# Eight fused layers: the order of copy and Gelu, a sum's bank and exponential's table at the edges of stages

## The chip, the cores and the metric

The kernel runs on the 8 cores of one Trainium2 chip. Each core takes 8 of the 64 batches through all layers by itself; no data passes between cores. The time is that of the slowest core, in microseconds (us) on the device, and a run's time is the whole execution; the span in a profile runs from the first to the last recorded instruction of a core.

## The reference

Four pairs of a cross attention and a feed-forward layer work on x (64, 128, 128) with a context of 77 rows per batch:

```python
x = x + L0_xattn(layernorm(x), ctx)   # 16 heads of 8
x = x + L0_ffn(layernorm(x))          # Gelu, router, 8 experts, top 2
x = x + L1_xattn(layernorm(x), ctx, mask)
x = x + L1_ffn(layernorm(x))          # silu, 8 experts, top 2
x = x + L2_xattn(layernorm(x), ctx)   # tanh of q and k, a null key
x = x + L2_ffn(layernorm(x))          # below
x = x + L3_xattn(ctx, mask, layernorm(x))   # keys from ctx and x
x = x + L3_ffn(layernorm(x))          # 4-bit quantised
```
The layer with the mixture, L2_ffn, for each token:
```python
up_s = einsum('th,seh->tse', xt, shared_up)
shared = einsum('tse,she->th', gelu(up_s), shared_down)
probs = softmax(xt @ router_w.T)
topk_p, topk_i = top_k(probs, 4)
gate = zeros_like(probs).at[rows, topk_i].add(topk_p)
act = gelu(einsum('th,reh->tre', xt, routed_up)) * gate[:, :, None]
return shared + einsum('tre,rhe->th', act, routed_down)
```

## The kernel before, in words

Each layer is a phase (0 to 7: attention, experts, attention, experts, tanh attention, mixture, attention, quantised). All of a core's x lies in SBUF (`x_all`, 128 x 8 x 128, fp32), and each weight is loaded whole, ahead of its phase. A phase handles its batch b in a fixed number of steps. It has two lists of pieces, heads (the work that fills its pipeline for batches 0 and 1) and steps. `order_of_steps` (L1852) writes one list for all engines: the heads of the next phase are laid between the last steps of the phase before it, except the last `LATE` of them, which follow these steps. `emit` goes through this list on each engine: TensorE (PE), ScalarE (ACT), VectorE (DVE) and GpSimd (POOL) each run their part of each piece in that order, and meet by semaphores only. So an instruction that waits holds all that its engine has behind it.

PSUM's eight banks pass from phase to phase: `released` says which semaphore frees a bank, and `take` waits for it at the bank's first use in the next phase. In the mixture, banks 0 to 2 hold the first product, 3 and 4 the transposes of the hidden rows, 6 the sum y over the second product, 7 x^T and the router's logits. In the last attention, banks 6 and 7 are those of its projections (`banks`), the first users being x^T (bank 7), k (bank 6) and q (bank 7).

Parts that the change touches:

- **Start of the kernel.** POOL clears w1_gate and wg1 (L2006, L2007), fills rows of w7_raw (L2011) and the two v4 tiles with ones (L2013, the null value's tile of the tanh attention), waits for the constants, then enters `emit`, where `gpsimd_head` of the first attention clears q_t and v (L668, L669) ahead of the first `norm_rstd` (L64, L66; a power of -0.5 gives 1/sqrt). DVE makes moments (L56, L58), then the normalised xn (L72). TensorE waits for the constants and the context (L2021, L2022), then turns xn (L208), projects k (L210), q (L220) and v (L223) and makes the scores (L252). ACT copies x^T (L390) and adds q's bias (L398); DVE copies k (L480) and v with its bias (L489), finds the maximum (L628), subtracts it (L639); ACT takes the exponential (L467). SP issues the loads one after the other, waits for `ones_in`, issues the two loads of the null value, and then waits for the end of phase 2 to load w6.
- **Tanh attention (phase 4) to mixture (phase 5).** The mixture has 8 heads and `LATE` 2, so its heads 0 to 5 stand ahead of the tanh attention's steps 13 to 18. On ACT `hidden(0)` (L1366 and L1367, the two Gelus of batch 0) is in head 4, ahead of step 17, whose `ot` copy (L852) feeds the out projection (L757) of the last batch, in step 18. DVE adds it to x (L901, L903). On TensorE heads 2 and 5 turn xn of batches 0 and 1 (L1293), 3 and 6 make the logits (`route`, L1297), 4 the first product (`product_up`, L1307); step 0 turns batch 2 and then makes the first product of batch 1. On DVE `router.shift` (L981, L983) feeds POOL's `exponential` (L987, a power of e), `probabilities` and `choose` (L997 to L1021) make the gates, `gate` (L1412) scales the hidden rows. There is one xn, one set of moments and one rstd for all.
- **Mixture to last attention (phase 6).** `turn_h` (L1320) turns the hidden rows, ACT copies them (L1375), `product_down` (L1330) sums over the experts in y, DVE adds y to x (`add_out`, L1416), and the next sum waits for that. The attention has 10 heads and `LATE` 6: its heads 0 to 3 (the two layer norms of batch 0, then `norm_begin` of batch 1 on DVE and the transpose L208 on TensorE) stand ahead of the mixture's steps 29 to 32, the projections k (L216) and q (L220) behind. Its exponential (L463) is the first function of its table after the Gelus.

No table load is written in the code: one is put in front of the first function that is not in the loaded set (`ACT_TABLE_LOAD`, with the line of that function).

## Time and profile before

| what | value |
|---|---|
| median of 3 runs | 797.75 us |
| profiled execution | 796.74 us, span of core 4 795.2 us |
| spans of cores 0 to 7 | 785.1, 785.9, 786.9, 791.0, 795.2, 792.9, 791.2, 789.6 us |
| busy: TensorE, VectorE, ScalarE, GpSimd | 90%, 61%, 48%, 17% of the span |
| weight loads of TensorE | 76%, beside its matmuls |
| DMA | 16.72 MB, most of it in the first tenth |

The table is one core's execution: a matmul row's busy time says that TensorE is occupied, not that it runs at its peak, and its granted clock is given by stretches (1.00 is 2.4 GHz, 0.50 is 1.2 GHz). In a row of the timeline the number in brackets is how long the engine stood idle before it, and behind the arrow what ended that.

### The profile page before, as it was taken

Reading aid. Unit: us, or ns where it says so; the run is one execution under the profiler, and the core shown is the slowest. Engines: PE = TensorE matmul, PEld = TensorE weight load, DVE = VectorE, ACT = ScalarE, POOL = GpSimd, SP = SyncE. Lnnn points to the kernel's source line nnn. Section 1 sums busy time; section 2 is a strip of 40 time slices with the busy share of each in tenths; the row PEclk is TensorE's granted clock in tenths of the full one; section 3 lists DMA queues with packets and bytes.
Section 4 is the critical chain, followed back from the end, with each engine's and each line's share of the span. In section 5 each row is a group of like instructions: output and inputs, shape, how many; then the busy total and the mean of one; then the engine's idle time right before and its main releaser. Section 6 shows DMA issues by size and latency. Waiting matters only on the chain.

```text
span 795.2 us, 18390 instructions; the slowest of 8 cores (785.1 to 795.2 us)
## 1 busy us (share of the span) xinstructions
PE 714.1 (90%) x5769; PEld 601.6 (76%) x5769; DVE 483.0 (61%) x1381; ACT 384.8 (48%) x982; POOL 132.9 (17%) x218
## 2 busy tenths in 40 slices
PE   4998999999999799999999996997999999999754
PEld 2776999877887799998888784775877767776632
DVE  2898467698888576764343434762445656765544
ACT  2676333265665422224334332544777767766510
POOL 3210242200000122111000004641002111201110
PEclk9999799999999999999999998999999999999885
DMA  6940000000000020000000000000000000000000
GB/s 162 317 175 2 2 1 2 2 1 1 2 1 2 2 107 2 3 1 2 1 2 1 2 1 2 1 1 2 1 2 2 1 2 8 2 1 8 1 8 7
DMA packets 4373, 16.72 MB, mean 21 GB/s; under 512 B 684, under 2 KB 3309, under 8 KB 3514
## 3 DMA queue, kind: packets, MB, share of 16 engines
q1 hardware_dynamic: 4138, 15.48, 6.1%
q8 instruction: 51, 0.84, 0.4%
q14 instruction: 40, 0.33, 0.1%
q10 hardware_dynamic: 144, 0.08, 0.0%
HBM read 15.03 MB, written 0.52 MB: 20 GB/s over the span
## 4 chain that ended last, share of the span: by engine, by line
PE 68%; issue 11%; DVE 11%; ACT 5%; POOL 3%; DVEq 1%; DMA 0%; ACTq 0%; POOLq 0%
PE banks L1096 8%; PE banks L294 5%; PE banks L1108 4%; PE banks L773 4%; PE banks L234 4%; PE banks L816 3%; PE banks L216 3%; PE banks L223 3%; PE banks L272 2%; PE banks L220 2%; PE banks L317 2%; PE banks L1307 2%; PE banks L793 2%; PE banks L757 2%; PE banks L252 2%
## 5 line engine op out<-in xcount | busy, mean ns | idle before, releaser
L1096 PE MATMUL banks<-part_xn_t,w 128*128 128x128 f32 x768 | 103.7, 279 | 0.3 <-DVE part_h L1195 0.3
L1096 PEld LDWEIGHTS banks<-part_xn_t,w 128*128 128x128 f32 x768 | 95.3, 195 | 1.2 <-issue 1.2
L64 POOL TENSOR_SCALAR rstd<-moments 128x1 f32<-128x1 f32 x64 | 12.2, 190 | 467.1 <-DVE moments L58 466.8
L1108 PE MATMUL banks<-w,part_h 128*128 128x128 f32 x512 | 74.7, 279 | 0.1
L294 PE MATMUL banks<-constants,part_probs 128*77 128x128 f32 (+1 forms) x512 | 74.6, 282 | 0.2 <-issue 0.2
L294 PEld LDWEIGHTS banks<-constants,part_probs 128*77 128x77 f32 (+1 forms) x512 | 62.1, 151 | 9.8 <-issue 8.0
L1108 PEld LDWEIGHTS banks<-w,part_h 128*128 128x128 f32 x512 | 64.8, 192 | 1.0 <-issue 0.2
L628 DVE TENSOR_REDUCE part_peak<-banks 128x4 f32<-128x820 f32 (+1 forms) x48 | 44.8, 933 | 30.5 <-PE banks L272 26.1
L987 POOL TENSOR_TENSOR r_ex<-constants,r_shifted 128x8 f32<-128x8 f32 (+1 forms) x24 | 50.0, 2082 | 77.7 <-DVE r_shifted L983 77.7
L1208 DVE SCALAR_TENSOR_TENSOR x_all<-banks,part_gates,x_all 128x128 f32<-128x128 f32 x128 | 44.4, 347 | 21.7 <-PE banks L1108 16.5
L463 ACT ACTIVATE part_probs<-banks,part_minus_peak 128x205 f32<-128x205 f32 x128 | 53.3, 433 | 3.4 <-DVE part_minus_peak L637 3.4
L1159 ACT ACTIVATE part_silu<-banks 128x256 f32<-128x256 f32 x64 | 24.5, 382 | 52.4 <-PE banks L1096 46.1
L434 ACT ACTIVATE part_probs_t<-banks 77x512 f32<-77x512 f32 x64 | 37.9, 592 | 21.7 <-PE banks L294 21.5
L542 DVE TENSOR_TENSOR part_probs<-part_probs,part_recip 128x820 f32<-128x820 f32 (+1 forms) x48 | 45.1, 939 | 3.4
L440 ACT ACTIVATE part_probs_t<-banks 77x512 f32<-77x512 f32 (+1 forms) x64 | 37.9, 593 | 8.7 <-PE banks L294 8.7
L66 POOL TENSOR_TENSOR rstd<-rstd,constants 128x1 f32<-128x1 f32 x64 | 37.2, 581 | 10.1 <-POOL rstd L64 0.9
L816 PEld LDWEIGHTS banks<-v,part_probs_t 78*128 78x128 f32 x256 | 32.2, 192 | 7.4 <-issue 7.4
L272 PE MATMUL banks<-part_k_t,part_q_t 64*128 64x205 f32 x256 | 32.5, 373 | 0.0
L816 PE MATMUL banks<-v,part_probs_t 78*128 78x65 f32 x256 | 32.2, 269 | 0.0
L539 DVE RECIPROCAL part_recip<-part_total 128x8 f32<-128x8 f32 (+1 forms) x64 | 12.0, 187 | 33.2 <-ACT part_probs L463 31.1
L321 PE MATMUL banks<-part_probs_t,part_v 77*64 77x128 f32 x256 | 28.8, 293 | 3.5 <-ACT part_probs_t L440 3.4
L450 ACT ACTIVATE w<-banks 128x256 f32<-128x256 f32 x32 | 12.3, 383 | 38.6 <-PE banks L322 38.6
(238 smaller groups left out, 1576.5 us busy)
## 6 DMA issues: line engine op xcount, KB each, us to landing
w<-in_w SPq DMA_DIRECT2D x1, 3076.0 KB, 25.8
w<-in_w SPq DMA_DIRECT2D x1, 2064.0 KB, 15.9
w<-in_w SPq DMA_DIRECT2D x1, 2060.0 KB, 15.3
w<-in_w SPq DMA_DIRECT2D x1, 2049.5 KB, 30.2
w<-in_w SPq DMA_DIRECT2D x1, 2049.0 KB, 9.0
w<-in_w SPq DMA_DIRECT2D x1, 1160.0 KB, 32.4
x_all<-in_x SPq DMA_DIRECT2D x4, 128.0 KB, 11.3
out_x<-x_all SPq DMA_DIRECT2D x4, 128.0 KB, 1.7
```

Of the source, the lines that this page charges most:

```text
L272: last = nc.tensor.matmul(score[:, r, c * NK:(c + 1) * NK], q_t[par][rows, ch * S:(ch + 1) * S], k_t[par][rows, ch * NK:(ch + 1) * NK], st ...
L294: last = nc.tensor.transpose(pt[part][0:height, j * 128:(j + 1) * 128], p[:, r, keys], k.ident)
L434: nc.scalar.activation(probs_t[0:C, 0, :], pt[0][0:C, :], ACT.Copy).then_inc(t0_free, 1)
L440: nc.scalar.activation(probs_t[0:height, 1, :], pt[1][0:height, :], ACT.Copy).then_inc(t1_free, 1)
L463: last = nc.scalar.activation(p[:, r, c * NK:(c + 1) * NK], score[:, r, c * NK:(c + 1) * NK], ACT.Exp, bias=minus_peak[:, h:h + 1], scale= ...
L542: nc.vector.tensor_tensor(p, p, recip[0][:, :].rearrange("p (r s) -> p r s", r=2).unsqueeze(3).to_broadcast([S, 2, SL, NK]), ALU.mult).the ...
L628: nc.vector.tensor_reduce(peak[:, :].rearrange("p (r s) -> p r s", r=2), heads_of(raw, NK), AX, ALU.max).then_inc(peak_done, 1)
L816: last = nc.tensor.matmul(pv[:, r, c * VD:(c + 1) * VD], probs_t[gg][:, r, c * S:(c + 1) * S], v[vp][:, gg * HG + 2 * c + r, :], start=Tru ...
L987: self.nc.gpsimd.tensor_tensor(self.ex, self.k.euler[:, 0:1].to_broadcast([128, self.e]), self.shifted, ALU.pow).then_inc(self.r.ex_ready, 1)
L1096: last = nc.tensor.matmul(up[n % UPS][:, j * 128:(j + 1) * 128], w_in[:, col:col + 128], xn_t[b % 2][:, :], start=True, stop=True)
L1108: last = nc.tensor.matmul(down[m % 2][:, i * 128:(i + 1) * 128], h[m % 4][:, (2 * i + c) * 128:(2 * i + c + 1) * 128], w_out[:, (u * PER + ...
L1208: nc.vector.scalar_tensor_tensor(out=row, in0=down[m % 2][:, i * 128:(i + 1) * 128], scalar=gates[bb % 2][:, e:e + 1], in1=row, op0=ALU.mu ...
```

## The change

- First attention: ACT computes a one-column exponential of q_t[0] into `exp_first` before anything else, once the first memset is done; TensorE waits for the context only at the first k projection; POOL waits for the constants only after its memsets, and fills the v4 tiles in its steps 1 and 2.
- Mixture: the Gelus of batch 0 go from head 4 to head 6, behind the tanh attention's last steps; in step 0 the first product of batch 1 stands ahead of the transpose of batch 2; the moments and 1/sqrt of batch 2 are taken in head 5, and xn of batch 2 in head 6, ahead of shift(1); y lies in bank 5.
- Last attention: its head 3 and all later ones stand behind the mixture's last step (`LATE` 7), and a one-column exponential stands on ACT at head 3.

```diff
--- before.py
+++ after.py
@@ -153,6 +153,7 @@
     minus_peak = sb("minus_peak", [S, HG]) if FUSED else None
     recip = [sb(f"recip{i}", [S, HEADS if layer == 0 else HG]) for i in range(2 if layer == 0 else 1)]
     ybias = sb("ybias", [128, 128]) if layer == 1 else None
+    exp_first = sb("exp_first", [128, 1]) if layer != 1 else None
     score = k.psum[:, 0:2, :]
     pt = [k.psum[:, 2 + i, :] for i in range(2)]
     pv = k.psum[:, 4, :]
@@ -207,6 +208,8 @@
             nc.tensor.wait_ge(k.norm.xn_ready, x0 + b + 1)
             last = nc.tensor.transpose(bank[:, 0:128], (xn2 if layer == 3 else k.norm.xn)[:, :], k.ident)
         elif name == "k" and layer == 0:
+            if b == 0:
+                nc.tensor.wait_ge(k.ctx_loaded, 16)
             last = nc.tensor.matmul(bank[:, 0:C], wk, ctx_in, start=True, stop=True)
         elif name == "k":
             m = 4 if layer == 1 else 2
@@ -413,8 +416,15 @@
         last.then_inc(w_free[i % 2], 1)
 
     def scalar_head(act, j):
+        if layer == 0 and j == 0:
+
+            act.wait_ge(zeroed, 1)
+            nc.scalar.activation(exp_first[:, :], q_t[0][:, 0:1], ACT.Exp)
         if j == 0:
             act.wait_ge(k.loaded[phase], k.loads[phase])
+        if layer == 3 and j == LN + 1:
+
+            nc.scalar.activation(exp_first[:, :], k.ident[:, 0:1], ACT.Exp)
         if j >= LN + 1:
             i = AHEAD[j - LN - 1]
             evacuate_act(0, i, before(-1, i))
@@ -667,6 +677,7 @@
             for i in range(2):
                 nc.gpsimd.memset(q_t[i][:, :], 0.0).then_inc(zeroed, 1)
                 nc.gpsimd.memset(v[i][:, :], 0.0).then_inc(zeroed, 1)
+            pool.wait_ge(k.const_loaded, 16)
         b, part = divmod(j, LN + 1)
         if b < 2 and part < LN:
             norm_rstd(k, pool, n0 + LN * b + part)
@@ -679,6 +690,9 @@
             norm_rstd(k, pool, n0 + LN * (b + 2) + g)
         if guest:
             guest.pool(pool, i, 1)
+        if layer == 0 and i in (1, 2):
+
+            nc.gpsimd.memset(k.v4[i - 1][:, :, :], 1.0).then_inc(k.ones_in, 1)
         if layer == 0 and i == 4:
             k.apart.masks(pool)
 
@@ -1270,7 +1284,7 @@
     router = Router(k, E, 4, False, (2 * NB, 16 * NB))
     up = k.psum[:, 0:3, :]
     ht = [k.psum[:, 3 + i, :] for i in range(2)]
-    y = k.psum[:, 6, 0:128]
+    y = k.psum[:, 5, 0:128]
 
     xt, logits = k.psum[:, 7, 0:128], k.psum[:, 7, 128:128 + E]
     xt_full, xt_ready, up_full, act_done, h_ready = sem("xt_full"), sem("xt_ready"), sem("up_full"), sem("act_done"), sem("h_ready")
@@ -1323,7 +1337,7 @@
     def product_down(pe, b):
         pe.wait_ge(ht_out, 3 * b + 3)
         if b == 0:
-            take(pe, 6)
+            take(pe, 5)
         else:
             pe.wait_ge(x_done, b)
         for c in range(NCH):
@@ -1344,7 +1358,11 @@
         b, s = divmod(n, SUBS)
         if b == NB:
             return product_down(pe, NB - 1)
-        if s == 0:
+        if b == 0 and s == 0:
+
+            product_up(pe, 1)
+            turn_x(pe, 2)
+        elif s == 0:
             if b + 2 < NB:
                 turn_x(pe, b + 2)
             if b + 1 < NB:
@@ -1377,7 +1395,7 @@
     def scalar_head(act, j):
         if j in (2, 5):
             x_out(act, j // 5)
-        if j == 4:
+        if j == 6:
             hidden(act, 0)
 
     def scalar_step(act, n):
@@ -1428,14 +1446,14 @@
             router.shift(dve, logits, 0)
             norm_end(dve, 1)
         if j == 5:
+            norm_begin(dve, 2)
             router.probabilities(dve, 0)
             choose(dve, 0)
         if j == 6:
-            norm_begin(dve, 2)
+            norm_end(dve, 2)
             router.shift(dve, logits, 1)
         if j == 7:
             gate(dve, 0)
-            norm_end(dve, 2)
 
     def vector_step(dve, n):
         b, s = divmod(n, SUBS)
@@ -1462,8 +1480,8 @@
 
 
     def gpsimd_head(pool, j):
-        if j in (0, 2, 6):
-            norm_rstd(k, pool, n0 + {0: 0, 2: 1, 6: 2}[j])
+        if j in (0, 2, 5):
+            norm_rstd(k, pool, n0 + {0: 0, 2: 1, 5: 2}[j])
         if j in (4, 6):
             router.exponential(pool, j // 6)
 
@@ -1478,7 +1496,7 @@
     me.head = dict(tensor=tensor_head, scalar=scalar_head, vector=vector_head, gpsimd=gpsimd_head)
     me.step = dict(tensor=tensor_step, scalar=scalar_step, vector=vector_step, gpsimd=gpsimd_step)
     me.released = {i: [(act_done, NB)] for i in range(3)}
-    me.released |= {3: [(ht_out, 3 * NB)], 4: [(ht_out, 3 * NB)], 6: [(x_done, NB)], 7: [(xt_ready, NB), router.shift_done(NB - 1)]}
+    me.released |= {3: [(ht_out, 3 * NB)], 4: [(ht_out, 3 * NB)], 5: [(x_done, NB)], 7: [(xt_ready, NB), router.shift_done(NB - 1)]}
     me.x_ready = lambda b: (x_done, b + 1)
     me.xn_turned = (xt_full, NB)
 
@@ -1846,7 +1864,7 @@
 
 PHASE = {0: attention, 1: experts, 2: attention, 3: experts, 4: tanh_attention, 5: mixture, 6: attention, 7: quantised}
 
-LATE = {5: 2, 6: 6}
+LATE = {5: 2, 6: 7}
 
 
 def order_of_steps(layers):
@@ -1946,7 +1964,6 @@
         sb("odd_phases", [128, odd])
         set_up(range(0, PHASES, 2))
 
-        layers[5].released[5] = layers[4].released[5]
         order = order_of_steps(layers)
         block = ctx.enter_context(nc.Block())
 
@@ -2010,16 +2027,12 @@
 
                 nc.gpsimd.memset(k.w7_raw[last_rows:128, 384 * i + 256:384 * i + 384], 1.0).then_inc(k.rows_filled, 1)
 
-                nc.gpsimd.memset(k.v4[i][:, :, :], 1.0).then_inc(k.ones_in, 1)
-
             pool.wait_ge(k.rows_filled, 4)
-            pool.wait_ge(k.const_loaded, 16)
             emit(pool, "gpsimd")
 
         @block.tensor
         def _(pe):
             pe.wait_ge(k.const_loaded, 16)
-            pe.wait_ge(k.ctx_loaded, 16)
             emit(pe, "tensor")
 
         @block.scalar
```

## Rows read from the trace of the kernel before

**Rows 1.** The page, part 4: the chain that ended last, share of the span.
```profile
PE 68%; issue 11%; DVE 11%; ACT 5%; POOL 3%; DVEq 1%; DMA 0%; ACTq 0%; POOLq 0%
```
**Rows 2.** Timeline, start of core 4: start us, us, engine, line, operation [idle before <-releaser].
```profile
1.69 0.97 POOL L2013 MEMSET v<- 78x1040 f32 x1
...
4.62 0.53 POOL L668 MEMSET part_q_t<- 128x512 f32 x1 [0.70 <-DMA constants<-in_constants]
...
5.46 0.18 DVE L58 BATCH_NORM_AGGREGATE moments<-stats 128x2 f32<-128x6 f32 x1
...
6.84 0.19 POOL L64 TENSOR_SCALAR rstd<-moments 128x1 f32<-128x1 f32 x1
...
8.87 1.28 ACT L390 ACT_TABLE_LOAD   x1 [8.87 <-PE banks L208]
...
13.27 2.39 PE L252 MATMUL banks<-part_k_t,part_q_t 128*128 128x308 f32 x4 [1.38 <-ACT part_q_t L398]
...
13.89 0.29 DVE L489 TENSOR_TENSOR part_v<-banks,bias_rows 77x128 f32<-77x128 f32 x1 [3.26 <-DMA bias_rows<-in_L_xattn_bout]
...
15.77 0.80 DVE L628 TENSOR_REDUCE part_peak<-banks 128x8 f32<-128x616 f32 x1 [1.59 <-PE banks L252]
```
**Rows 3.** Timeline of core 4 from the tanh attention into the mixture.
```profile
483.38 1.28 ACT L1366 ACT_TABLE_LOAD   x1 [1.61 <-PE banks L1307]
...
485.75 0.60 ACT L852 ACTIVATE part_o_t<-banks 128x512 f32<-128x512 f32 x1
...
486.86 2.02 PE L757 MATMUL banks<-w,part_o_t 128*128 128x128 f32 x16 [3.30 <-ACT part_o_t L852]
...
488.99 0.29 DVE L901 TENSOR_TENSOR part_y<-banks,bias_rows 128x128 f32<-128x128 f32 x1 [1.23 <-PE banks L757]
...
490.80 1.22 DVE L1412 TENSOR_TENSOR part_h<-part_h,part_gates 128x1024 f32<-128x1024 f32 x1
...
490.93 1.50 POOL L66 TENSOR_TENSOR rstd<-rstd,constants 128x1 f32<-128x1 f32 x1
...
492.40 2.90 POOL L987 TENSOR_TENSOR r_ex<-constants,r_shifted 128x16 f32<-128x16 f32 x1
...
493.25 0.45 PE L1293 MATMUL banks<-constants,xn 128*128 128x128 f32 x1 [4.23 <-DVE xn L72]
...
497.90 0.17 DVE L981 TENSOR_REDUCE r_peak<-banks 128x1 f32<-128x16 f32 x1 [1.71 <-PE banks L1297]
...
500.49 0.30 PE L1293 MATMUL banks<-constants,xn 128*128 128x128 f32 x1 [0.62 <-DVE xn L72]
```
**Rows 4.** Line 66 alone on core 4: duration ns min/median/max, first and last start.
```profile
L66 POOL TENSOR_TENSOR rstd<-rstd,constants x64: 545/548/1503, 7.2 to 685.5; 128x1 f32<-128x1 f32 x64
```
**Rows 5.** Window of core 4: length, busy of PE, PEld, DVE, ACT, POOL; PEclk, DMA share, GB/s.
```profile
493.30:500.40 7.10, 6.32 (x18) 3.85 (x18) 2.62 (x14) 2.87 (x6) 4.58 (x4) 0.60 0.00 0
```
**Rows 6.** Timeline of core 4 from the mixture into the last attention.
```profile
537.07 0.46 ACT L388 ACTIVATE kv<-banks,w 128x128 f32<-128x128 f32 x1 [1.38 <-PE banks L208]
...
537.36 2.25 PE L1330 MATMUL banks<-w,part_h_t 128*128 128x128 f32 x18 [0.39 <-DVE x_all L1416]
...
540.26 0.93 PE L216 MATMUL banks<-kv,w 128*128 128x205 f32 x4 [0.65 <-DVE x_all L1416]
...
550.96 1.28 ACT L463 ACT_TABLE_LOAD   x1
...
552.25 0.43 ACT L463 ACTIVATE part_probs<-banks,part_minus_peak 128x205 f32<-128x205 f32 x1
...
554.16 0.42 PE L266 MATMUL banks<-mrow,ones 128*128 128x154 bf16 x2 [2.61 <-ACT part_probs L463]
```
**Rows 7.** Windows behind the last attention's first Exp, core 4, then core 0.
```profile
552.20:576.40 24.20, 22.17 (x161) 17.70 (x162) 11.01 (x22) 17.09 (x57) 1.20 (x5) 0.86 0.00 1
...
547.40:568.90 21.50, 19.38 (x161) 15.25 (x162) 11.01 (x22) 17.09 (x58) 1.24 (x5) 1.00 0.00 1
```

## The prediction

> **What bounds the kernel now.** I read the page first: span 795.2 us on core 4, TensorE busy 90%. The chain that ended last [rows 1] is 68% TensorE and 11% issue; in the middle of a phase it holds nothing that the change touches. So I looked only at the places where TensorE stands idle and the change moves something: three edges, read in the timeline of core 4. They are the start [rows 2], the step from the tanh attention to the mixture [rows 3] and the step from the mixture to the last attention [rows 6]. Last I compared cores: all run the same program, so a stretch that lasts longer on one shows what its clock cost [rows 7]. In each row look at the start, the duration and the bracket, which says what the engine waited for.
>
> **Start.** Three things move. POOL clears q_t and v only after the constants (L668 at 4.62) and reaches the first 1/sqrt at 6.84, though its moments are there at 5.46 + 0.18 = 5.64 [rows 2]. Without the wait and without the two v4 memsets (0.97 each) the four memsets are done by about 4.3, so L64 starts some 0.2 behind the moments, at 5.8: 1.0 earlier. ACT loads its table at 8.87 for 1.28, in front of the copy of x^T; done in idle time this drops from the chain. The context wait goes behind the transpose; in this trace it was not the last wait. So the score products L252, 13.27 + 2.39 = 15.66, would end at 13.3, 2.3 earlier. But the next on VectorE is L489, which waits for the bias rows and starts at 13.89 whatever the engines do: 14.2 at its end, so the maximum L628 starts at 14.2 and not 15.77. Gain 1.6 (ends: 0, if a later load holds the batches back; 2.3, if the bias rows come earlier). The v4 memsets go to POOL's steps 1 and 2, where it idles; only the null values need them, hundreds of us later: nothing. Behind them on SP stand only those and w6's load.
>
> **Tanh attention to mixture.** Before [rows 3]: table load 483.38, Gelus, then the o^T copy at 485.75 and the out projection L757 at 486.86. With the Gelus behind it the copy starts about 483.5, 2.2 earlier, and L757 ends about 486.6. VectorE was free at 488.99 - 1.23 = 487.76 (it chooses the experts until then), so the sum for x gains only 1.2. Load and Gelus took 485.75 - 483.38 = 2.4; behind the copies, from about 484.4, they end near 486.8, still ahead of their readers; TensorE has product_up(1) in front of turn_x(2) and can run it from 487 to 489 instead of waiting.
> Next on VectorE come norm_end(2), whose moments are now taken early, shift(1) and gate(0) L1412: about 489.3 for the gate instead of 490.80, and 489.5 for POOL's power L987 instead of 492.40. Here something gets worse: L66 began 0.13 us behind L1412 and took 1.50, against a median of 0.55 [rows 3, 4]. Now L987 will begin right behind L1412. I charge the same 0.95: 489.5 + 2.9 + 0.95 = 493.3 (bounds 0 to 1.2, the length of L1412). From the end of this power (495.30) to the transpose of batch 3 (L1293 at 500.49) it was 5.2, of which L981 waited 1.71 for TensorE's routing product; that product is early now. So 3.5 remain: TensorE takes up batch 3 at 496.8, 3.7 earlier.
> Then the clock. Before, TensorE idled 4.23 ahead of 493.25 and the stretch behind it had a mean granted clock of 0.60: at 1.2 GHz for 0.4 x 2 x 7.1 = 5.7 us, in which the path waited mostly for other engines [rows 5]. Afterwards only transposes lie between 489 and 492 and nothing until 496.8, so the clock falls again, and now the work behind it is a full TensorE queue: half of 5.7 is lost, 2.8. Net 3.7 - 2.8 = 0.9 (ends: -0.9 for a low stretch of 9.2, 4.6 if neither the clock nor L1412 costs anything).
>
> **Mixture to last attention.** The sum in bank 5 frees bank 6, for which L216 waited 0.65 at 540.26 [rows 6]. But the transpose of the last attention's first batch now stands behind product_down(7) (L1330, ends 539.6), followed by its copy L388 (0.46), and with the hand-overs I estimate 1.0 for the two. VectorE's add_out(6) comes some 0.5 earlier because norm_begin(1) no longer stands ahead of it, so L1330 starts 0.5 earlier too; k0 lands at about 540.15. Gain 0.1 (0 to 0.65; -0.4 if L1330 does not move). The second layer norm's start moves behind and has over 8 us in hand before 551.
> The table load at 550.96 (1.28) stands in front of the first exponential, and TensorE idles 2.61 until 554.16. Loaded after the mixture's last copy, under product_down(7), it is hidden. Gain 1.3 (0 if it is not hidden).
> The first Exp starts at 552.25, 1.29 behind the start of its load [rows 6], so a load costs its own duration and no more. The Trainium skill (ScalarE: Activation LUTs, section "What ACT_TABLE_LOAD costs") counts a drain of about 1.38 us to each load, 2.66 in all; by it this term and the load in the start would each be 1.4 larger, and the sum 2.8. The trace disagrees: there is no such gap.
> Second effect: core 4 had the same 161 TensorE instructions behind this exponential in 24.2 us at a mean clock of 0.86, core 0 in 21.5 at 1.00 [rows 7]. The difference, 2.7, is the price of a clock that fell after that idle stretch. Core 0 ran the same order and was spared, so such a fall hangs by little; with 1.3 instead of 2.6 us of idle I expect no core to fall. Core 4, which sets the time, had paid it: gain 2.7 (ends 0 and 2.7).
>
> **Sum.** 1.6 + 0.9 + 0.1 + 1.3 + 2.7 = 6.6. The profiled execution took 796.74 us (span 795.2); 790.1 by it. The median of the runs, 1.0 above it, gives 797.75 - 6.6 = 791.2 (rounded up).
>
> **Rivals.**
> 1. The clock falls in the last attention all the same, or the slowest core is one that never paid: 2.7 missing, 793.9. For it: 2.6 idle us was not enough on core 0, so other things than this idle count. Against it: idle time is halved. 0.17.
> 2. The mixture's head keeps more of its 3.7: the gate does not hold POOL (0.95 more), or the clock stays up (2.8 more), 787.4 with both, 790.3 with the first alone. Against it: 4.6 idle us, more than the 4.23 that preceded the low stretch before. 0.13.
> 3. The start's gain doesn't arrive, because loads for batches 2 and 3 come no earlier: 792.8. For it: L489 already waits for a load. 0.09.
> 4. Slower than before: TensorE, slowed at 496.8 with all its work queued behind, stays at 1.2 GHz well into the mixture. Each us of that costs half a us, so beyond 5.7 + 2 x 6.6 = 19 us it eats all gains; with 25 us the time is 791.2 + 9.7 = 800.9. Against it: full work brought the clock back within 5.7 us. 0.03.
> The change may also not do what it says at a table load: another load could be put in at a copy (1.3 each, 793.8 with two). The copies behind Gelu in the mixture needed none (485.75), so 0.02. And if a load held ACT 1.4 us longer than its own row, two loads less would bring 2.8 more, 788.4; the start of the first Exp right behind its load leaves that 0.01.
>
> **How the numbers follow.** The forecast, 789.5 to 793, gets 0.55; it is the likeliest, so 791.2. The range reaches down to rival 2 (787.5) and up past rivals 1, 3 and the double load, to 795.5, since terms can miss together. 2% is 16 us, about what a measurement of this kernel tells from no change: every case but a long low clock lies well inside it. Faster 0.02, same 0.97, slower 0.01.
>
> **What would show it.** The profile after should have: L628 near 14.2; no table load at L390 or L463 behind the first idle ones; L757 near 484.6 minus the start's gain; L987 (the second) near 3.9 long; a clock near 0.5 behind the batch 3 transpose; clock 1.00 behind the first L463 on all cores. Times after the start are to be read from an edge's own first row. The forecast is wrong if the fall in the last attention remains, or if L1293 of batch 3 comes less than 2.5 us earlier against the mixture's first product.

## The result, and the profile after

Four runs of the changed kernel had a median of 786.79 us (786.04 to 786.89) beside 797.39 (795.56 to 797.75) for the kernel before on the same chip: a ratio of 0.9871, 95% interval [0.9859, 0.9883]. By the ratio that is 10.3 us, where 6.6 were forecast; the time lies 0.7 us below the range. Some executions of every kernel, of the one before too, have cores that are slowed throughout; they are left out of all times and ratios from here on.

**Start.** Timeline of core 3 (the slowest of the changed kernel), start us, duration us, engine, line, [idle before <-releaser], beside [rows 2]:

```profile
2.49 1.28 ACT L422 ACT_TABLE_LOAD   x1 [2.49 <-POOL part_q_t L678]
...
6.20 0.19 POOL L64 TENSOR_SCALAR rstd<-moments 128x1 f32<-128x1 f32 x1 [2.19 <-DVE moments L58]
...
11.35 2.39 PE L255 MATMUL banks<-part_k_t,part_q_t 128*128 128x308 f32 x4 [0.54 <-ACT part_q_t L401]
...
13.53 0.29 DVE L499 TENSOR_TENSOR part_v<-banks,bias_rows 77x128 f32<-77x128 f32 x1 [3.54 <-DMA bias_rows<-in_L_xattn_bout]
13.85 0.80 DVE L638 TENSOR_REDUCE part_peak<-banks 128x8 f32<-128x616 f32 x1
```

The table load sits in idle time, the score products L255 end at 13.7 and not 15.7, and the maximum L638 starts at 13.85, right behind the addition that waits for the bias rows, and no longer at 15.77 [rows 2].

**Tanh attention to mixture**, same view, beside [rows 3]:

```profile
482.02 0.60 ACT L866 ACTIVATE part_o_t<-banks 128x512 f32<-128x512 f32 x1 [1.50 <-PE banks L775]
...
482.81 1.28 ACT L1384 ACT_TABLE_LOAD   x1
...
483.13 2.02 PE L771 MATMUL banks<-w,part_o_t 128*128 128x128 f32 x16 [1.10 <-ACT part_o_t L866]
...
487.74 1.22 DVE L1430 TENSOR_TENSOR part_h<-part_h,part_gates 128x1024 f32<-128x1024 f32 x1
...
487.95 3.79 POOL L1001 TENSOR_TENSOR r_ex<-constants,r_shifted 128x16 f32<-128x16 f32 x1 [3.28 <-DVE r_shifted L997]
...
495.38 0.45 PE L1307 MATMUL banks<-constants,xn 128*128 128x128 f32 x1 [4.28 <-DVE xn L72]
...
495.61 4.07 PE L1321 MATMUL banks<-w,part_xn_t 128*128 128x512 f32 x6
```

The last copy L866 stands in front of the load and the Gelu. POOL's power begins 0.21 behind the start of the gate and takes 3.79. The transpose of batch 3 comes 16.0 us behind the mixture's first product at 479.39 (before 19.6, from 480.91 to 500.49), and behind it the six instructions of L1321 take 4.07, against 2.18 at 485.44: the clock is low there, at a granted 0.53 in this window (length, busy of PE, PEld, DVE, ACT, POOL, then PEclk), where [rows 5] have 0.60:

```profile
495.30:501.30 6.00, 5.92 (x18) 3.89 (x19) 2.70 (x12) 1.80 (x4) 2.40 (x4) 0.53 0.00 0
```

**Mixture to last attention**, timeline of core 3, beside [rows 6]:

```profile
533.28 1.28 ACT L427 ACT_TABLE_LOAD   x1
...
534.44 2.25 PE L1344 MATMUL banks<-w,part_h_t 128*128 128x128 f32 x18 [1.55 <-DVE x_all L1434]
...
537.50 0.93 PE L219 MATMUL banks<-kv,w 128*128 128x205 f32 x4 [0.70 <-ACT kv L391]
...
548.08 0.42 ACT L473 ACTIVATE part_probs<-banks,part_minus_peak 128x205 f32<-128x205 f32 x1
...
549.97 0.30 PE L269 MATMUL banks<-mrow,ones 128*128 128x154 bf16 x2 [1.17 <-ACT part_probs L473]
```

The window behind the first Exp, same columns as above, beside [rows 7]:

```profile
547.70:569.20 21.50, 20.15 (x166) 15.39 (x165) 11.59 (x25) 17.12 (x57) 1.67 (x5) 1.00 0.00 1
```

The load is hidden, TensorE waits 1.17 and not 2.61, and the clock stays at 1.00 on all eight cores.

**Where the time went.** I cut TensorE's stream at the same instructions in both traces, slowest core of each. Matmuls are counted from 0, and the gains are taken before rounding:

| stretch | before, core 4 | after, core 3 | gain | forecast |
|---|---|---|---|---|
| start, to the 468th matmul | 75.0 | 73.1 | 1.9 | 1.6 |
| to the 1995th | 197.5 | 197.8 | -0.4 | 0 |
| to the mixture's first product | 208.4 | 208.4 | 0 | 0 |
| mixture's head, 65 matmuls | 22.9 | 22.0 | 0.9 | 0.9 |
| to the last attention's first product | 36.5 | 36.1 | 0.3 | 0.1 |
| last attention, its first 103 | 22.8 | 18.6 | 4.2 | 4.0 |
| to the last part | 182.1 | 182.1 | 0 | 0 |
| last part, from matmul 5616 on | 50.1 | 47.2 | 2.9 | none |

The three edges gave about what was forecast (each within 0.3). The miss is the last row: a stretch in which no instruction was changed. Its first rows in the timeline of core 4 of the kernel before:

```profile
745.02 0.42 PE L266 MATMUL banks<-mrow,ones 128*128 128x154 bf16 x2 [0.47 <-ACT part_probs L463]
745.37 1.74 PE L272 MATMUL banks<-part_k_t,part_q_t 64*128 64x205 f32 x8
...
749.00 1.65 PE L1784 MATMUL banks<-w,part_hq_t 128*128 128x128 f32 x6
```

And in that of core 3 of the changed one:

```profile
738.14 0.30 PE L269 MATMUL banks<-mrow,ones 128*128 128x154 bf16 x2 [0.47 <-ACT part_probs L473]
738.36 0.97 PE L275 MATMUL banks<-part_k_t,part_q_t 64*128 64x205 f32 x8
...
740.34 0.94 PE L1802 MATMUL banks<-w,part_hq_t 128*128 128x128 f32 x6
```

The eight score products take 1.74 in the one and 0.97 in the other. The window over the first 40 matmuls of the last part says why. Before, core 4:

```profile
745.00:751.80 6.80, 6.78 (x40) 5.75 (x41) 2.64 (x5) 3.51 (x14) 0.00 (x0) 0.52 0.00 1
```

After, core 3:

```profile
738.10:742.00 3.90, 3.86 (x41) 3.35 (x42) 2.65 (x5) 2.77 (x11) 0.00 (x0) 1.00 0.00 0
```

The same work, 6.8 us at a granted 0.52 (1.2 GHz) and 3.9 at 1.00 (2.4 GHz); that is the whole 2.9. On cores 3, 4, 5 and 7 of the kernel before the clock fell 0.3 us ahead of this full queue, and the last part took 50.1 to 50.2; on cores 0, 1, 2 and 6 it fell some 5 us ahead, where it costs little (the stretch up to the last part is as long on all cores, within 0.1; the first 40 matmuls take 3.9 to 4.8), and the last part took 47.2 to 47.6. After the change every core but one (48.9) is at 46.7 to 47.4. A short last part is not always one whose start was spared: on cores 2 and 5 of the changed kernel a low stretch of 3.4 us lies on the same 40 matmuls, which take 5.4 at a granted 0.68; what is behind them takes 41.4 there against 43.4 on core 3, and the sum is 46.7. So the length of the last part depends on where all its low stretches lie, and only the step from 47.2 to 50.1 is the fall at its start. What the change had to do with it is for the experiments.

### The profile page after: what moved, and what is told of

The parts are those of the page before. It is cut to its first block, busy times and chain, and to the rows that moved or that the text cites. A ratio compares the mean times of both kernels' runs of the same rounds, so it can differ in the third digit from the quotient of the medians.

```text
span 785.4 us, 18392 instructions; the slowest of 8 cores (782.0 to 785.4 us)
## 1 busy us (share of the span) xinstructions
PE 711.4 (91%) x5769; PEld 598.4 (76%) x5769; DVE 483.1 (62%) x1381; ACT 385.6 (49%) x984; POOL 132.7 (17%) x218
## 4 chain that ended last, share of the span: by engine, by line
PE 66%; DVE 12%; issue 12%; ACT 5%; POOL 3%; DMA 1%; DVEq 1%; SPq 0%; ACTq 0%; POOLq 0%
PE banks L1110 8%; PE banks L297 5%; PE banks L1122 4%; PE banks L787 4%; PE banks L237 4%; PE banks L830 3%; PE banks L219 3%; PE banks L226 3%; PE banks L223 2%; PE banks L275 2%; PE banks L320 2%; POOL r_ex L1001 2%; PE banks L807 2%; PE banks L780 2%; PE banks L1344 2%
## 5 line engine op out<-in xcount | busy, mean ns | idle before, releaser
L638 DVE TENSOR_REDUCE part_peak<-banks 128x4 f32<-128x820 f32 (+1 forms) x48 | 44.8, 933 | 24.2 <-PE banks L275 21.3
L1222 DVE SCALAR_TENSOR_TENSOR x_all<-banks,part_gates,x_all 128x128 f32<-128x128 f32 x128 | 44.4, 347 | 22.1 <-PE banks L1122 16.9
L552 DVE TENSOR_TENSOR part_probs<-part_probs,part_recip 128x820 f32<-128x820 f32 (+1 forms) x48 | 45.1, 939 | 3.4
L1209 DVE TENSOR_TENSOR part_h<-banks,part_silu 128x256 f32<-128x256 f32 x64 | 27.0, 421 | 6.1 <-ACT part_silu L1173 5.2
## 6 DMA issues: line engine op xcount, KB each, us to landing
w<-in_w SPq DMA_DIRECT2D x1, 3076.0 KB, 22.9
w<-in_w SPq DMA_DIRECT2D x1, 2064.0 KB, 15.7
w<-in_w SPq DMA_DIRECT2D x1, 2060.0 KB, 13.9
```

The source lines that it names most:

```text
L552: nc.vector.tensor_tensor(p, p, recip[0][:, :].rearrange("p (r s) -> p r s", r=2).unsqueeze(3).to_broadcast([S, 2, SL, NK]), ALU.mult).the ...
L638: nc.vector.tensor_reduce(peak[:, :].rearrange("p (r s) -> p r s", r=2), heads_of(raw, NK), AX, ALU.max).then_inc(peak_done, 1)
L1222: nc.vector.scalar_tensor_tensor(out=row, in0=down[m % 2][:, i * 128:(i + 1) * 128], scalar=gates[bb % 2][:, e:e + 1], in1=row, op0=ALU.mu ...
```

## The experiments

"Last part" is always the stretch from matmul 5616 on (in kernels with added matmuls, from the same instruction), and a distance to it is measured to the matmul before, less than 0.1 us ahead. All kernels were run in 5 rounds with the kernel before beside them. The first four undo the change into its parts; each is the kernel before with one part of the change.

Theory A: the 50.1 us hang on the clock's fall in the last attention alone. Theory B: the mixture's head, which sets where the clock rises again, decides too.

**exp3_alone**: only the table load ahead of the last attention.
```diff
+    exp_first = sb("exp_first", [128, 1]) if layer != 1 else None
...
+        if layer == 3 and j == LN + 1:
+            nc.scalar.activation(exp_first[:, :], k.ident[:, 0:1], ACT.Exp)
```


> The kernel before with one line added: the one-column exponential on ACT at the last attention's head 3. Theory A: the last 3 us that the prediction missed hang on the same clock fall. The cores that fell behind the first exponential (3, 4, 5, 7) were also the ones with the long end (50.1 us from matmul 5616 to the last instruction, the others 47.2 to 47.6). Without that fall no core has the long end: this kernel gains 1.3 + 2.7 + 3 = 7 us, to about 790.6, and its end takes 46.7 to 49 on every core. Theory B: the short end of the changed kernel comes from the start or the mixture's head, or from chance. Then the gain here is 1.3 + 2.7 = 4, to 793.6, and some cores keep an end of 50.

Measured: ratio 0.9947 [0.9929, 0.9966], a gain of 4.2. The times come in two groups, five from 791.0 to 791.9, near theory A's 790.6, and three from 794.3 to 795.8. The trace is of one of the three (794.25). Six of its cores have what theory A wants: no fall behind the first Exp, last part 46.7 (one 48.9). But cores 2 and 7, at 792.5 and 792.7 the slowest, have a fall at 537, which one core of the kernel before has too, none behind the first Exp, and yet a last part of 50.1 or 50.2. Theory A alone doesn't hold.

**start_alone**: only the edits of the start.
```diff
+        if layer == 0 and j == 0:
+            act.wait_ge(zeroed, 1)
+            nc.scalar.activation(exp_first[:, :], q_t[0][:, 0:1], ACT.Exp)
...
+            if b == 0:
+                nc.tensor.wait_ge(k.ctx_loaded, 16)
...
+            pool.wait_ge(k.const_loaded, 16)
...
+        if layer == 0 and i in (1, 2):
+            nc.gpsimd.memset(k.v4[i - 1][:, :, :], 1.0).then_inc(k.ones_in, 1)
```


> The kernel before with only the start's edits (one-column exponential at the beginning, context wait at the first k, POOL's memsets ahead of its wait for the constants, v4 tiles in POOL's steps 1 and 2). The prediction's term: 1.6, and the score products 2.3 earlier with L489's wait for the bias rows in the way. Theory A: the batches come 1.6 to 2.2 earlier up to 75 us, some of it is lost again at the first experts, where the clock falls, and the end of 50 stays: 795.5 to 796.5. Theory B: the start also moves the later clock falls, the long end disappears: 792 to 793.

Measured: 794.61 us, ratio 0.9977 [0.9960, 0.9993]: 1.8 us, the forecast's 1.6. Five cores keep the fall in the last attention and the 50.1.

**mix_head_alone**: only the mixture's head.
```diff
+        if b == 0 and s == 0:
+            product_up(pe, 1)
+            turn_x(pe, 2)
+        elif s == 0:
...
-        if j == 4:
+        if j == 6:
             hidden(act, 0)
...
-        if j in (0, 2, 6):
-            norm_rstd(k, pool, n0 + {0: 0, 2: 1, 6: 2}[j])
+        if j in (0, 2, 5):
+            norm_rstd(k, pool, n0 + {0: 0, 2: 1, 5: 2}[j])
```


> The kernel before with only the mixture's head changed (Gelus in head 6, product_up(1) ahead of turn_x(2), batch 2's moments in head 5, its xn ahead of shift(1)); the sum stays in bank 6. From the first product of batch 0 to the second transposes of batch 1 (matmul 3799 to 3864): 22.9 before, 20.6 to 22.1 here as in the changed kernel, by the length of the low stretch. Predicted net term 0.9. Theory A: total gain 0.9 to 2, 795.6 to 796.7, the fall in the last attention and the end of 50 stay on some cores. Theory B: the long end goes with the mixture's head, total gain about 4.

Measured: 792.40 us, ratio 0.9944 [0.9929, 0.9959]: 4.5 us for an edit whose own stretch gains 0.9 (22.9 to 21.8 or 22.1 on seven cores). The last attention has its table load in front of the first Exp as before, and yet no core has the full fall behind it; six have none (11.1 us for its 57 matmuls, with a fall: 14.0) and two a short one (12.6); five cores pay 1.6 for a short fall at 533 to 537; and no core has the 50.1 (47.2 to 47.6). Theory B holds.

**bank_late_alone**: only the sum's bank and the order at the mixture's end.
```diff
-    y = k.psum[:, 6, 0:128]
+    y = k.psum[:, 5, 0:128]
...
-LATE = {5: 2, 6: 6}
+LATE = {5: 2, 6: 7}
```


> The kernel before with only y in bank 5 and 7 late heads of the last attention. Predicted term 0.1 (-0.4 to 0.65). Both theories: 0.1 to 0.4 earlier at the first k projection, within noise in the time, 797 to 797.6. If the time falls by 3, these edits move the clock's falls.

Measured: 796.66 us, ratio 0.9994 [0.9981, 1.0006]: 0.5 us, not told from none; its stretch goes from 36.5 to 36.1 on all cores. The four parts sum to 11.0 where the whole change gave 10.3; intervals of 1.0 to 1.5 us each way on the parts don't tell the two sums apart. That parts overlap is read from the traces: exp3_alone and mix_head_alone each remove the full fall behind the first Exp.

**Theory C.** In the mixture's head the clock falls and rises again. From there TensorE has a nearly full queue, so each later edge lies at a nearly fixed distance behind this rise, whatever the start of the kernel took, and the later falls and the last part should go by this distance. From the rise to the last part it is 246.1 us on core 4 of the kernel before and 237.1 on core 3 of the changed one: 4.9 less up to the last attention's first product, as the low stretch ends later in the mixture's shorter head, and 4.2 less in the last attention. The traces of the runs so far fit it; what it had to stand was a kernel in which nothing but the distance changes. Rival D: the 50.1 us lie in the last part itself, wherever it starts.

**before_pad** and **after_pad**: work added in the middle of the last attention, where TensorE is full, to the kernel before and to the changed one.
```diff
         elif name in ("v", "vc"):
             n_v = min(512, wide)
+            for n_p in (n_v,) if layer == 3 and b == 4 and c == 0 else ():
+                nc.tensor.matmul(bank[0:C, 0:n_p], ctx_in, wv[:, 0:n_p], start=True, stop=True)
```
In after_pad the tuple is `(n_v, n_v, 128)`.

> The kernel before, with one projection of values (128x512, two MATMUL instructions, 0.86 us by the pitch of L226 and L228) issued once more in batch 4 of the last attention: pure work added to a full TensorE. Left as it was: everything else; the output is the same. Theory C (what the last part of the kernel costs depends on how far behind the clock's rise in the mixture it begins): on the cores whose last part began 246.1 us behind that rise and took 50.1 us, it now takes 46.4 to 47.6; these are the slowest cores, so the kernel gets FASTER by 1 to 2.5 us although work was added (795 to 796 against 797). Rival D (the last part takes 50.1 for a reason that lies in the part itself): it stays at 50.1 and the kernel is 0.9 us slower, 798.

> The changed kernel with two such projections and a quarter of one more in batch 4 of the last attention (about 1.9 us of added TensorE work). Theory C: the last part, 47.2 us on the cores where it begins 237.2 us behind the rise, changes by more than nothing, most likely back to 50.1, so that the kernel loses 1.9 + 2.9 = 4.8 us (791.5 against 786.8). Rival D: the last part is unchanged, 1.9 us slower, 788.7.

Measured: before_pad 795.04 us, ratio 0.9967 [0.9943, 0.9991]. The work is there (its stretch is 0.9 longer on most cores), and the kernel is faster. after_pad 791.78 us, ratio 0.9932 [0.9906, 0.9957]; the changed kernel had 0.9871: 1.9 us of work cost about 5. Window at the start of the last part, before_pad, core 6 (its slowest):

```profile
744.60:749.50 4.90, 4.90 (x43) 3.97 (x42) 2.55 (x5) 2.79 (x12) 0.00 (x0) 0.77 0.01 2
```

The same of after_pad, core 6 (its slowest), again 40 matmuls at half the clock in 6.9 us:

```profile
740.20:747.10 6.90, 6.90 (x40) 5.84 (x41) 2.57 (x5) 3.60 (x14) 0.00 (x0) 0.51 0.00 0
```

All eight cores of after_pad have 50.1 or 50.2; none of before_pad has. Set out by the distance from the end of the low stretch in the mixture (by the record of the granted clock) to the last part:

```
kernel           distance us      last part us
after            237.0 to 237.2   47.2 to 47.4
norm_between     238.1 to 238.6   46.6 to 46.8
after            238.5 to 238.6   46.7 (one core 48.9)
after_pad        239.0 to 239.3   50.1 to 50.2   (8 cores)
after_no_exp3    239.9 to 240.3   47.3 to 47.5
mix_head_alone   240.4 to 240.6   47.2 to 47.6   (8 cores)
exp3_alone       241.8 to 242.0   46.7 (one core 48.9)
after_no_exp3    242.6 to 242.7   50.1           (2 cores)
before           243.7            47.4 to 47.6   (cores 0, 1, 2)
before_pad       244.3 to 244.5   46.4 to 46.5
before_pad       245.4            47.3
before           246.0 to 246.1   50.1 to 50.2   (cores 3, 4, 5, 7)
exp3_alone       245.9 to 246.0   50.1 to 50.2   (cores 2, 7)
before_pad       246.9 to 247.2   47.3 to 47.6
before           247.4            47.2           (core 6)
```

The run after_no_exp3 comes next. Cores 0 to 2 of the kernel before differ from 3, 4, 5 and 7 between rise and last part by the fall behind the first Exp, worth 2.8; some 0.4 of it is lost again, as the clock rises later in the head. So the kernel before paid this fall twice, once on the spot, and once by moving the last part into a place where the next fall hits its full queue. The table has three such places, 239.0 to 239.3, 242.6 to 242.7 and 245.9 to 246.1, with shorter last parts between them, so it is not that more distance is worse. Rival D falls. Two things stay open: the two single cores with 48.9, both at the far end of a group that otherwise has 46.7, and where exactly 50.1 ends (bank_late_alone has a core with 47.3 at 246.3). How the chip comes to its decision I don't claim to know from this. The Trainium skill (TensorE: Matmul & The Clock Gate, section "Part 1: The HAM clock gate") calls the watch behind it free-running, not reset by the kernel. By that a fall would have no fixed place in the program, and the traces agree so far: on the eight cores of one execution, at the same code, the falls lie at different instructions (in the mixture of the changed kernel 11.3 us behind the first product on core 3, and 14.6 on core 1).

**after_no_exp3**: the changed kernel without the load ahead of the last attention.
```diff
-        if layer == 3 and j == LN + 1:
-            nc.scalar.activation(exp_first[:, :], k.ident[:, 0:1], ACT.Exp)
```


> The changed kernel without the Exp that loads the table ahead of the last attention: the load stands in front of the first exponential again, 1.28 us. My forecast gave this part 1.3 + 2.7 = 4.0, the 2.7 for a clock that falls behind the idle stretch. Theory C: with the mixture's head as the change has it (clock rises at the same distance ahead of the last attention on all cores), the run of the mixture's head alone showed no core with the full fall behind the first exponential, so only 1.3 comes back there, and the rest of the difference depends on where the last part begins: 1.3 later it begins 238.5 to 239.8 us behind the rise; at 239.0 to 239.3 it took 50.2, so it may lose 3 more: 788 to 791. Rival (the 2.7 is this idle stretch's own price): falls on at least half of the cores at 550, 790.8.

Measured: 791.03 and 790.61 us, two times and so no ratio, some 4 over the changed kernel's 786.79. The 57 matmuls take 12.6 on six cores, with a short low stretch, and 13.9 on two with the long one, against 9.7: 2.9 or 4.2, of which 1.4 is the load. The last part starts 239.9 to 240.3 behind the rise and takes 47.3 to 47.5; on the two cores with the long fall the distance is 242.6 to 242.7 and it takes 50.1. So neither theory was right in full: some fall does come back with the load on every core, but mostly half of it, and the rest of the 4.1 us by which its slowest core, again core 3, is longer is 0.3 in the last part and about 1 in the early stretches. Which of the falls a core gets goes with the distance again.

**norm_between**: the changed kernel, VectorE's norm_end(2) between shift(1) and gate(0).
```diff
-            norm_end(dve, 2)
             router.shift(dve, logits, 1)
+            norm_end(dve, 2)
```


> The changed kernel with one order changed: VectorE does norm_end(2) between shift(1) and gate(0), not ahead of shift(1). The gate still starts right behind the shift's last operation plus 0.35. My step 2 held that POOL's power L1001 (3.79 us, against 2.91 alone) is lengthened by the gate's 1.22 us that begins with it. By that the power begins 0.35 earlier or so and is lengthened by the gate as before, 3.7 to 3.8 long: the transpose of batch 3 comes 0.3 earlier, and the kernel is within 1 us of the changed one unless the distances move (786 +- 2). Rival: the lengthening is not the gate's but comes from the start beside it; then with 0.35 us between them the power takes 2.9 and batch 3 comes 1.2 earlier.

Measured: 785.35 us, ratio 0.9844 [0.9800, 0.9888]. The rows, timeline of core 0:

```profile
486.73 2.91 POOL L1001 TENSOR_TENSOR r_ex<-constants,r_shifted 128x16 f32<-128x16 f32 x1 [3.02 <-DVE r_shifted L997]
486.79 1.23 DVE L1430 TENSOR_TENSOR part_h<-part_h,part_gates 128x1024 f32<-128x1024 f32 x1
```

The power now starts 0.06 ahead of the gate, not 0.21 behind it, and takes 2.91, on all eight cores; the gate beside it takes 1.23, as ever. It is the gate that holds POOL, as the forecast had it, but only if the gate starts first; my expectation here didn't see that the edit turns the two starts round, and the rival's numbers came: batch 3 is 14.9 us behind the first product, not 16.0, and the head takes 19.5 to 20.0 instead of 20.6 to 22.2, as the low stretch is shorter too; of that 1.4 us arrive in the median, which the intervals don't tell from the changed kernel.

**keep_clock**: the changed kernel with matmuls whose result nobody reads where TensorE idles ahead of batch 3.
```diff
+    def fill(*columns):
+        for n in columns:
+            nc.tensor.matmul(k.psum[:, 6, 0:n], k.ident, w_up[:, 0:n], start=True, stop=True)
...
+            if b == 1:
+                fill(512, 512, 512, 512)
...
+        if n == 1:
+            take(pe, 6)
+            fill(128)
```


> The changed kernel with matmuls whose result nobody reads (into bank 6): 4 of 128x512 (3.4 us) in the mixture's step 4 ahead of the transpose of batch 3, where TensorE idles 4.3 us, and one of 128 columns in step 1. My forecast of step 2 priced the low clock behind this idle stretch at 2.8 us. If the idle stretch is what lets the clock fall and that price is right, no core shows a low clock from 495 on and the next instructions (L1321 x6, 4.07 us) take 2.2: 2 to 3 us faster at the first layer of the mixture. But by theory C all later edges then lie at other distances, so the end time may move by -3 to +3 beside it: 782 to 789. Rival: the clock falls all the same, because the work before 491 is sparse already, and the filler costs up to 3 us if it then runs at half speed: 787 to 790.

Measured: 783.75 us, ratio 0.9827 [0.9793, 0.9861]. No core has a low stretch in the mixture. Timeline of core 3, the rows that took 0.45 and 4.07 before:

```profile
491.53 0.30 PE L1307 MATMUL banks<-constants,xn 128*128 128x128 f32 x1 [0.96 <-DVE xn L72]
491.67 2.16 PE L1321 MATMUL banks<-w,part_xn_t 128*128 128x512 f32 x6
```

The head takes 19.3 on all cores, against 22.0 on five of the changed kernel and 20.7 on three. So the low clock cost 2.7 on those five, where my forecast had 2.8.

**tail_clock**: the same in the last phase, where TensorE waits for VectorE.
```diff
         t = own(b)
+        for _ in range({(NB - 2, XT): 2, (NB - 1, XT): 3, (NB - 2, HT): 1, (NB - 1, HT): 4}.get((b, op), 0)):
+            nc.tensor.matmul(k.psum[:, 7, :], k.ident, k.w5[:, 0:512], start=True, stop=True)
         before_op(pe, b, op)
```


> The changed kernel with matmuls that nobody reads (into bank 7, 0.86 us each at full clock) in the idle stretches of the last phase, where TensorE waits for VectorE's quantising: one ahead of the transpose of h of batch 6 (idle 0.93), two ahead of x of batch 6 (2.27), three ahead of x of batch 7 (3.29), four ahead of h of batch 7 (3.92). If idle time is what holds the clock low there, the clock stays up behind 757 and the pairs L1791 and L1796 take 0.83 instead of 1.51, L1802 0.94 instead of 1.62: some 4 us in all, 783. If the filler is not enough, it runs at half speed itself, 1.7 us each, outlasts the idle stretches and costs 1 to 3 us each: 790 to 794.

Measured: 782.9 to 783.2 us, ratio 0.9813 [0.9751, 0.9876]. In the profile the last part goes from 47.2 to 43.3 or 43.4 on the five cores that start it 237 us behind the rise, and from 46.7 or 48.9 to 45.1 or 45.2 on the others. Timeline of the changed kernel, core 3, last batch:

```profile
767.93 1.51 PE L1791 MATMUL banks<-w,part_xq_t 128*128 128x352 f32 x2 [0.52 <-ACT part_xq_t L1810]
769.70 1.51 PE L1796 MATMUL banks<-w,part_xq_t 128*128 128x352 f32 x2 [0.26 <-PE banks L1791]
```

The same of tail_clock, core 3, where the two products stand in lines 1793 and 1798:

```profile
766.40 0.83 PE L1793 MATMUL banks<-w,part_xq_t 128*128 128x352 f32 x2 [0.52 <-ACT part_xq_t L1812]
767.49 0.83 PE L1798 MATMUL banks<-w,part_xq_t 128*128 128x352 f32 x2 [0.26 <-PE banks L1793]
```

**keep_between** and **keep_tail**: norm_between with filler `fill(512, 512, 512)` in the mixture, and that together with tail_clock.

> The changed kernel with both edits of the mixture's head that gained alone: norm_end(2) between shift(1) and gate(0) (785.9), and filler for TensorE ahead of the transpose of batch 3 (783.8), here three matmuls (2.6 us), since the idle stretch is 3.0 now. If both are additive (the power 0.9 shorter, no low clock): 782.9, and less than 20.6 - 2 us from the mixture's first product to its 65th later one. By theory C the end of the kernel moves by -1 to +3 beside that: 782 to 786. If three matmuls are too few, the clock falls as in the changed kernel and the time is 786.

> keep_between and tail_clock in one kernel. If both hold, the gains add: 779 to 780. If the filler in the last phase runs at half speed, it is 4 to 8 us slower than keep_between.

Measured: keep_between ratio 0.9829 [0.9747, 0.9912], 783.6 to 784.7 us: no better than keep_clock, though its head takes 18.1 instead of 19.3 on every core. Its last part takes 47.3 to 47.6 on all cores, where keep_clock has 46.4 to 47.5; that may be part of the missing 1.2. The rest is not shown: the early stretches differ by several us from core to core and execution to execution, which hides a difference of this size. keep_tail ratio 0.9778 [0.9714, 0.9843], 778.9 to 781.5 us: the two gains add, and this interval lies wholly below that of the changed kernel. It is the fastest of all, some 7 us under the changed kernel and 17 to 18 under the one before.

## Why the prediction missed, step by step

- **Start, 1.6**: held. 1.9 in the trace, 1.8 alone; the bias rows are what caps it, as said, and they let L499 start 0.36 earlier (13.53, before 13.89), which is the 0.3 more.
- **Mixture's head, raw 3.7**: held, 3.6. The charge for POOL behind the gate was 0.95; the power took 3.79 for 2.91, and norm_between took it away. The clock fell and cost 2.7 on the slowest core, 2.8 was said. Net 0.9 in its own stretch. The low stretch itself was longer than the 5.7 us that I had taken from [rows 5], 10.2 on core 3 (490.7 to 501.0), but only its last 5.6 lay on the full queue behind 495.38. What failed is to take the 0.9 as all that this edit does to the time: alone it gave 4.5, since it moves the clock's rise nearer to what follows, and with that the full fall at the last attention and the one at the start of the last part are gone.
- **Bank and order, 0.1**: 0.3 in the trace, within its bounds. L219 now waits 0.70 for the copy L391, as the forecast had it; from the end of the product (534.44 + 2.25) to L219 at 537.50 it is 0.8, where I had estimated 1.0.
- **Table load, 1.3, and the fall behind it, 2.7**: held, 4.2 for 4.0 in the whole change. But the 2.7 isn't owned by this edit alone: the mixture's head alone took that fall away as well. That a load costs its own duration holds in the changed kernel too: the Exp behind the load at 2.49 starts at 3.78, 1.29 later. The Trainium skill (ScalarE: Activation LUTs, section "What ACT_TABLE_LOAD costs") has a drain of about 1.38 us on top, which no load here shows.
- **The sum** is the step that failed. It added three edges and held everything between and behind them still: the last part stood in it at nothing, without a reason given. The last part gave 2.9 more, and with it the 6.6 come to 9.5, of the 9.9 that the two slowest cores are apart; the rest is start, bank and last attention, under-sized by 0.7 together, less 0.4 lost in the early stretch. The rows for it were in the trace of the kernel before: I compared core 4 with core 0 behind the first Exp [rows 7] and not in the last 50 us, where the same comparison has 50.1 against 47.4 and a clock of 0.52 in a full queue. Neither of the two signs that I had named for a wrong forecast came (no fall in the last attention, batch 3 earlier by 3.6 and not less than 2.5): they too looked only at the edges.
- **Rival 2** named a time close to the measured one (787.4, without the gate's hold and with the clock up), by luck. Neither came: both costs were there, and were removed only by norm_between and keep_clock. **Rivals 1, 3 and 4** did not come. The range had no room for a gain outside the three edges.

## What to carry to other kernels

Where cores run the same program, cut all of them at the same instructions, over the whole span and not only at the edges of a change: here the stretch with two lengths had a clock in it that could go either way, and edits far upstream tipped it. Forecast such a stretch as two cases with both lengths, for gain and for loss; an edit worth 0.9 in its own stretch was worth 4.5, and 0.9 us of added work made a kernel faster. Where the trace shows a low clock with a full queue behind an idle stretch of TensorE, a few matmuls into a free bank kept it up in both places tried: count them from the pitch of such a matmul, so that they end before the wait does, and measure, since they move all later edges as well.

## What the runs showed of the hardware that I had not expected

- A low stretch of TensorE's clock can lie on a full queue (from 744.7 us in the kernel before, TensorE busy 6.78 of the 6.80 us from 745.00). The idle time stood ahead of the fall, 1.67 us in front of L1781 at 743.60. Where the fall comes decides its price: 2.9 us there, and nothing on core 3 of the changed kernel, where the low stretch began 5.0 us ahead of the last part and was over. Half a microsecond of distance decides as much: last part 46.7 at 238.5, 50.2 at 239.0.
- VectorE's gate (1.22 us, both inputs in SBUF) holds POOL's power if it starts first: power at 487.95, 0.21 behind the gate, 3.79 long. If the power starts first, by 0.06, neither is longer (2.91 and 1.23, on all eight cores of norm_between). The Trainium skill (SBUF — State Buffer, section "SBUF: two separate sides") has the pair of ports that the two share as a lock for whole instructions, whoever starts first. The first case agrees (0.88 longer, where 1.01 of the gate was left); by that rule the gate of the second would have waited nearly 2.9 us, and it did not.
- The last 18 to 28 us of the kernel have a granted clock of 0.50 (1.2 GHz) on every core, before and after the change. In tail_clock ten matmuls of 128x512 that nobody reads, whose rows add up to 9.2 us, made the last part 3.8 us shorter.
